# Four layers of a small network in two sequence halves: half a step apart instead of side by side, with the rotations on VectorE and the tables spread over the layers

**Profiler page.** The page is one execution under the profiler, slowest core; times in us unless marked ns, Lnnn a source line. Parts: engine busy times, 40 slices in busy tenths (PEclk is TensorE's granted clock), DMA queues, the critical chain, the costliest instruction groups (busy, mean ns, idle before and its releaser), DMA issues.

```text
span 1628.7 us, 24955 instructions
## 1 busy us (share of the span) xinstructions
PE 1502.6 (92%) x9524; PEld 810.7 (50%) x9524; DVE 1062.1 (65%) x1803; ACT 808.1 (50%) x1433; POOL 342.0 (21%) x247
## 2 busy tenths in 40 slices
PE   3677788998899999999999999999998999999996
PEld 1243365443367433333333333333344888888885
DVE  6844465431666799999999999999046424252424
ACT  1223322115333588888888888888921222222221
POOL 6344410011100266656663000000000000000000
PEclk8758898999999899999999999999999999999998
DMA  8000020129684644444444333330266101010010
GB/s 282 5 0 6 6 78 1 52 110 260 192 267 180 156 100 100 100 100 100 100 101 74 62 62 62 62 62 10 60 180 202 52 1 52 1 37 16 1 52 26
DMA packets 90359, 137.13 MB, mean 84 GB/s; under 512 B 9920, under 2 KB 53056, under 8 KB 90240
## 3 DMA queue, kind: packets, MB, share of 16 engines
q1 hardware_dynamic: 83192, 110.09, 26.8%
q0 software_dynamic: 6912, 25.17, 5.3%
q10 hardware_dynamic: 136, 0.28, 0.1%
HBM read 92.52 MB, written 42.99 MB: 83 GB/s over the span
## 4 chain that ended last, share of the span: by engine, by line
PE 47%; DVE 27%; issue 18%; POOL 3%; DMA 2%; SPq 1%; ACT 1%; DVEq 0%; POOLq 0%; ACTq 0%
DVE mx L994 20%; PE psum L1501 11%; PE psum L1514 6%; PE psum L1440 4%; PE psum L1313 3%; PE psum L1301 3%; PE psum L1480 3%; PE psum L1355 2%; PE psum L1426 2%; PE psum L1344 2%; PE psum L1346 2%; PE psum L1345 2%; POOL rstd L560 1%; PE psum L1217 1%; PE psum L1246 1%
## 5 line engine op out<-in xcount | busy, mean ns | idle before, releaser
L994 DVE TENSOR_REDUCE mx<-psum 128x1 f32<-128x512 f32 x1024 | 636.4, 685 | 60.4 <-PE psum L1313 60.3
L747 ACT ACTIVATE probs<-psum 128x512 f32<-128x512 f32 x1024 | 554.2, 597 | 81.8 <-PE psum L1426 51.9
L1313 PE MATMUL psum<-kst,qst 48*128 48x512 f32 x1024 | 376.9, 455 | 9.3 <-DVE mx L994 9.1
L1426 PE MATMUL psum<-qst,kst 50*128 50x512 f32 x1024 | 375.0, 456 | 0.0
L1440 PE MATMUL psum<-probs,vg 128*32 128x256 f32 x4096 | 328.5, 393 | 0.0
L1313 PEld LDWEIGHTS psum<-kst,qst 48*128 48x128 f32 x1024 | 152.4, 185 | 228.6 <-issue 194.2
L1501 PE MATMUL psum<-x3h,tern_sb 128*128 128x512 f32 x512 | 199.3, 389 | 0.8 <-DVE x3l L1121 0.8
L1501 PE MATMUL psum<-x3l,tern_sb 128*128 128x512 f32 x512 | 199.2, 389 | 0.0
L1440 PEld LDWEIGHTS psum<-probs,vg 128*32 128x32 f32 x4096 | 81.1, 108 | 177.2 <-issue 97.8
L1426 PEld LDWEIGHTS psum<-qst,kst 50*128 50x128 f32 x1024 | 155.6, 185 | 20.5 <-ACT probs L747 10.4
L632 POOL TENSOR_TENSOR rstd<-varr,mhalf 128x4 f32<-128x4 f32 x8 | 8.1, 1012 | 742.7 <-DVE varr L1108 742.7
(11 more groups left out here) (191 smaller groups left out, 1607.2 us busy)
## 6 DMA issues: line engine op xcount, KB each, us to landing
qk_dram<-parts SPq DMA_DIRECT2D x16, 1024.0 KB, 4.2
wabs<-tern POOLq DMA_DIRECT2D x24, 512.0 KB, 5.5
qst<-qk_dram SPq DMA_DIRECT2D x96, 128.0 KB, 5.0
kst<-qk_dram SPq DMA_DIRECT2D x96, 128.0 KB, 7.5
wraw<-tern POOLq DMA_DIRECT2D x24, 512.0 KB, 3.8
v_dram<-vpad SPq DMA_DIRECT2D x16, 512.0 KB, 3.3
vg<-v_dram SPq DMA_DIRECT2D x16, 512.0 KB, 6.9
x1t<-x_feat SPq DMA_DIRECT2D x4, 1024.0 KB, 10.2
```

Source lines behind the costliest of these rows:

```text
L747: nc.scalar.activation(probs[GH * (kt % 2) + 2 * p + r][:, a * HALF:a * HALF + HALF], psum[:, score_bank(c, e), :], ACT.Exp, scale=DK ** - ...
L994: nc.vector.tensor_reduce(mx[c % 2][:, j, qt, a:a + 1], psum[:, max_bank(c, m), :], AX.X, ALU.max).then_inc(mx_read, 2)
L1313: mm(psum[:, max_bank(c, m), :], qst[c % 3][k, p, P * qt:P * qt + P], kst[c % 3][k, p, a * HALF:a * HALF + HALF], start=True, stop=True).t ...
L1426: mm(psum[:, score_bank(c, e), :], kst[c % 3][k, p, P * kt:P * kt + P], qst[c % 3][k, p, a * HALF:a * HALF + HALF], start=True, stop=True) ...
```

**Timings so far.**

| what | value |
|---|---|
| median of 3 runs | 1628.73 us (1625.52 to 1629.63) |
| the profiled execution's own time | 1630.5 us |
| its span in the profile | 1628.7 us |
| TensorE (PE) busy | 1502.6 us (92%) |
| VectorE (DVE) busy | 1062.1 us (65%) |
| ScalarE (ACT) busy | 808.1 us (50%) |
| GpSimd (POOL) busy | 342.0 us (21%) |

**Computes.**

```python
DEPTH, DIM, DFF, VOCAB = (4, 64, 256, 512)
h = jnp.einsum('blv,dv->bld', x, Win) + bin
def body(h, p):
    y = jax.nn.silu(layernorm(h, l1w, l1b))
    y = sconv(y, pr + 1j * pi, lr + 1j * li)   # powers of a complex number along the sequence
    h = h + y * scl
    y = layernorm(h, l2w, l2b)
    y = jax.nn.silu(jnp.einsum('bld,fd->blf', y, w1) + b1_)
    y = jnp.einsum('blf,df->bld', y, w2) + b2_
    return (h + y, None)
h, _ = jax.lax.scan(body, h, xs)
h = layernorm(h, lnl_w, lnl_b)
return jnp.einsum('bld,vd->blv', h, Wout) + bout
```

**Change tried.** Half 1 runs about a quarter of a layer behind half 0: the work of the halves is issued interleaved on every engine, half 1's feed-forward part of a layer beside half 0's first layernorm of the next. Four banks of PSUM that held one half's feed-forward columns each are now shared by the halves. The products with sin (im_in, im_p) go from GpSimd to VectorE. Before the layers all tables are made to 64 columns; layer 0's is completed alone, the others' in the layers, with the last two steps' products by sin on ScalarE. The weights of all four layers are loaded at the start. GpSimd adds the output bias to single tiles, three for each layer and four behind the last, instead of four tiles at once. The output projection takes the tiles of half 0 first.

The diff, cut to its core (new lines; those that they replace are in the kernel above):

```diff
-        ps_f = [[psum[:, 4 + 2 * s + k, :] for k in range(2)] for s in range(2)]
+        ps_f = [[psum[:, 4 + 2 * c + b, :] for b in range(B)] for c in range(FC)]
...
+        QUARTERS = (0, 2, 1, 3)
+        tile_at = lambda n: 4 * QUARTERS[n // 4] + n % 4
+        proj_bank = lambda n: (0, 2)[n % 2] if n < NT // 2 else (1, 3, 0, 2)[n % 4]
+        TABLES_FOR = {(9, 0): 5, (8, 1): 8, (9, 1): 10, (8, 2): 12, (9, 2): 14, (8, 3): 16, (9, 3): 18}
...
+            for b in range(B):
+                sp.dma_start(w1t[DH * b:DH * b + DH, :, :], w1.rearrange("i d f -> d i f")).then_inc(ld_w, 16)
+            sp.dma_start(w2t[:, :, :, :], w2.rearrange("i (c f) d -> f i c d", c=FC)).then_inc(ld_w, 16)
             for b in range(B):
...
+            def bias_tiles(n0, n1):
+                for t in map(tile_at, range(n0, n1)):
+                    nc.gpsimd.tensor_tensor(xres[:, t, :], xres[:, t, :], pr[:, R_BOUT:R_BOUT + D], ALU.add).then_inc(xres_biased, 1)
             pool.wait_ge(ld_const, 48)
...
+            for i in range(NL):
+                for n in (2 * i, 2 * i + 1):
+                    for s in range(2):
+                        ln_rstd(n, s)
+                if i == 0:
+                    pool.wait_ge(ld_xres, 16)
+                pool.wait_ge(z_ready[1], 2 * i + 2)
+                bias_tiles(3 * i, 3 * i + 3)
             for s in range(2):
                 ln_rstd(2 * NL, s)
+            bias_tiles(3 * NL, NT)
...
+            def hidden_l0(i, s):
                 for c in range(FC):
+                    act.wait_ge(up_done[s], FC * i + c + 1)
+                    nc.scalar.activation(g[s][:, c, :, :], psum[:, 4 + 2 * c:6 + 2 * c, :], ACT.Silu, bias=pc[:, Q_B1 + i * FC + c:Q_B1 + i * FC + c + 1]).then_inc(g_ready[s], 1)
+            def table_products(k, l):
+                n = 2 ** k
+                act.wait_ge(table_in, TABLES_FOR[k, l])
+                nc.scalar.activation(ta[:, 0:n], sin[:, l, 0:n], ACT.Identity, scale=unit[:, 1, k, l:l + 1]).then_inc(products, 1)
+                nc.scalar.activation(tb[:, 0:n], sin[:, l, 0:n], ACT.Identity, scale=unit[:, 0, k, l:l + 1]).then_inc(products, 1)
+            first_h(0)
+            square(0, 0)
+            copy_centered(0, 0)
...
+            square(0, 1)
+            copy_centered(0, 1)
+            first_norm(0, 0)
+            table_products(9, 0)
+            for i in range(NL):
+                if i > 0:
+                    square(2 * i, 0)
+                    hidden_l0(i - 1, 1)
+                    copy_centered(2 * i, 0)
+                    if i == 1:
+                        table_products(8, 1)
+                    first_norm(i, 0)
+                    if i == 1:
+                        table_products(9, 1)
+                    square(2 * i, 1)
+                    copy_centered(2 * i, 1)
+                    square(2 * i + 1, 0)
+                    first_norm(i, 1)
+                else:
+                    first_norm(i, 1)
+                    square(2 * i + 1, 0)
+                copy_centered(2 * i + 1, 0)
+                if 0 < i < NL - 1:
+                    table_products(8, i + 1)
+                second_norm(i, 0)
+                square(2 * i + 1, 1)
+                hidden_l0(i, 0)
+                copy_centered(2 * i + 1, 1)
+                if 0 < i < NL - 1:
+                    table_products(9, i + 1)
+                second_norm(i, 1)
+            square(2 * NL, 0)
+            hidden_l0(NL - 1, 1)
+            copy_centered(2 * NL, 0)
             for s in range(2):
+                if s == 1:
...
+            def extend(k, l):
+                n = 2 ** k
+                lower = lambda table: table[:, l, 0:n]
+                upper = lambda table: table[:, l, n:2 * n]
+                unit_of = lambda r: unit[:, r, k, l:l + 1]
+                nc.vector.scalar_tensor_tensor(upper(cos), lower(cos), unit_of(0), ta[:, 0:n], ALU.mult, ALU.subtract).then_inc(table_in, 1)
+                nc.vector.scalar_tensor_tensor(upper(sin), lower(cos), unit_of(1), tb[:, 0:n], ALU.mult, ALU.add).then_inc(table_in, 1)
+            def extend_alone(k, l):
+                if k < 8:
+                    dve.wait_ge(power_chain, 1 + 5 * k + 6 * (k // 3))
+                else:
+                    dve.wait_ge(table_in, 2)
+                n = 2 ** k
+                nc.vector.tensor_scalar(ta[:, 0:n], sin[:, l, 0:n], unit[:, 1, k, l:l + 1], None, ALU.mult)
+                ts(tb[:, 0:n], sin[:, l, 0:n], unit[:, 0, k, l:l + 1], None, ALU.mult, ALU.bypass)
+                extend(k, l)
+            def extend_with_products(k, l):
+                dve.wait_ge(products, 2 * PRODUCT[k, l])
+                extend(k, l)
+            for k in range(6):
                 double(k, 0, NL)
             dve.wait_ge(func_ready, 1)
...
+            for i in range(NL):
+                nc.vector.tensor_scalar(cscl[:, i, :], center, pc[:, Q_SCL + i:Q_SCL + i + 1], None, ALU.mult).then_inc(cscl_ready, 1)
...
+            def rotate_in(i, s):
+                sl = slice(s * HALF, s * HALF + HALF)
+                dve.wait_ge(table_in, (5 if s == 0 else 7) if i == 0 else TABLES_FOR[8 + s, i] + 2)
+                dve.wait_ge(y_ready[s], i + 1)
+                nc.vector.tensor_tensor(re_in[s][:, :], cos[:, i, sl], y[s][:, :], ALU.mult).then_inc(dve_chain, 1)
+                nc.vector.tensor_tensor(im_in[s][:, :], sin[:, i, sl], y[s][:, :], ALU.mult).then_inc(dve_chain, 1)
+                ch.n += 2
...
+            def rotate_re(i, s):
+                dve.wait_ge(dve_chain, ch.n - 1)
+                nc.vector.tensor_tensor(re_p[s][:, :], cos[:, i, s * HALF:s * HALF + HALF], zr[s][:, :], ALU.mult).then_inc(re_p_ready[s], 1)
+            def rotate_im(i, s):
+                dve.wait_ge(dve_chain, ch.n)
+                nc.vector.tensor_tensor(im_p[s][:, :], sin[:, i, s * HALF:s * HALF + HALF], zi[s][:, :], ALU.mult).then_inc(im_p_ready[s], 1)
+            def add_scan(i, s):
+                dve.wait_ge(centered[s], 2 * i + 2)
+                dve.wait_ge(im_p_ready[s], i + 1)
+                tt(re_p[s][:, :], re_p[s][:, :], im_p[s][:, :], ALU.add)
+                nc.vector.scalar_tensor_tensor(h[:, s, :], re_p[s][:, :], pc[:, Q_SCL + i:Q_SCL + i + 1], h[:, s, :], ALU.mult, ALU.add).then_inc(h_ready[s], 1)
+            def add_ffn(i, s):
+                dve.wait_ge(h_ready[s], 2 * i + 2)
+                dve.wait_ge(down_done[s], i + 1)
+                nc.vector.scalar_tensor_tensor(h[:, s, :], ps_c[s], pc[:, Q_B2 + i:Q_B2 + i + 1], h[:, s, :], ALU.add, ALU.add).then_inc(h_ready[s], 1)
...
             def layer(i):
                 if i == 0:
+                    double(6, 0, 1)
+                    ln_var(0, 0)
+                    extend_alone(7, 0)
+                    square_unit(8)
+                    extend_alone(8, 0)
+                    ln_var(0, 1)
+                    ln_scale(0, 0)
+                    square_unit(9)
+                else:
+                    ln_var(2 * i, 0)
+                    add_ffn(i - 1, 1)
+                    if i == 1:
+                        extend_with_products(8, 1)
+                    ln_scale(2 * i, 0)
+                rotate_in(i, 0)
+                scan_re(i, 0)
+                if i > 0:
+                    ln_var(2 * i, 1)
+                scan_im(i, 0)
+                rotate_re(i, 0)
                 if i == 0:
+                    ln_scale(0, 1)
+                rotate_im(i, 0)
                 if i == 0:
+                    extend_with_products(9, 0)
+                else:
+                    if i == 1:
+                        extend_with_products(9, 1)
+                    ln_scale(2 * i, 1)
+                add_scan(i, 0)
+                rotate_in(i, 1)
+                ln_var(2 * i + 1, 0)
+                scan_re(i, 1)
+                scan_im(i, 1)
+                rotate_re(i, 1)
+                ln_scale(2 * i + 1, 0)
+                rotate_im(i, 1)
+                add_scan(i, 1)
+                if i == 0:
+                    double(6, 1, NL)
+                elif i < NL - 1:
+                    extend_with_products(8, i + 1)
+                ln_var(2 * i + 1, 1)
+                add_ffn(i, 0)
+                ln_scale(2 * i + 1, 1)
+                if i == 0:
+                    double(7, 1, NL)
+                    nc.vector.memset(w(14), 0.0).then_inc(table_in, 1)
+                elif i < NL - 1:
+                    extend_with_products(9, i + 1)
...
+            def keep_h(i, s):
+                pe.wait_ge(hc_copied[s], 2 * i + 1)
+                mm(ps_c[s], center, h[:, s, :], start=True, stop=False)
+            def center_scan(i, s):
+                if s == 0:
+                    pe.wait_ge(cscl_ready, i + 1)
+                pe.wait_ge(re_p_ready[s], i + 1)
+                mm(ps_c[s], cscl[:, i, :], re_p[s][:, :], start=False, stop=False)
+                pe.wait_ge(im_p_ready[s], i + 1)
```

(203 more changed lines are left out.)

68 lines of the change are left out of this document (22 added, 46 removed).

**Effect.** New time over old: 0.9919, so faster.

The changed kernel took 1614.73 us (median of 20 runs, 1607.51 to 1633.98), the kernel before 1628.61 us (20 runs). The ratio is 0.9919, with a 95% interval from 0.9895 to 0.9944: faster by about 13 us, a third of the 37 us that were forecast.

A forecast was written before the change was run, and what follows sets the result against it. The prediction took one long dependency through all engines, with both halves at the same point, to bound the first network's layers. Its terms, 13 + 20 + 4 = 37 us less, gave about 1592 us, range 1574 to 1612.

The forecast's parts named there:

- 34 to 35 us a layer: Layers 1 to 3 with the halves skewed: 34 to 35 us each, saving 13, 4 and 3 us, together 20.
- The rotations: In each layer, on VectorE: four products more, but no cases like the 1.75 us product; VectorE stays near 20 us.
- about 4 us: Behind the last layer: half 0's tiles start the output projection earlier, for about 4 us.
- layer 0: Layer 0 with its start: 13 us less, as the 12.4 us doubling shrinks and the tables ahead get shorter.
- The slower way, queues that block one another,: All four layers: interleaved queues block, clock stays 0.62, about 48 us each, 27 us more, 1643 us; slower had chance 0.08.

**Why the gain was a third of what was forecast.**

**The main cause of the 13 us is the tables.** With the halves side by side as they were and only the last two table steps of layers 1 to 3 spread over the layers, the kernel took 1614.56 us, the whole change 1614.73 us. So the tables suffice, and all the rest of the change brings nothing on balance: what it gains early it loses later. In the kernel before, the last step held VectorE for 12.4 us inside layer 0, and TensorE stood idle for 5.3 us ahead of layer 1. With the tables alone moved that idle time was 0.3 us, and layer 1 began 6.8 us earlier. Of these only 2.0 us were gained inside layer 0, where layer 1's own table steps still held VectorE for 8.2 us; 4.8 us were gained ahead of it, because GpSimd's small products, beside a table step for all four layers at once, had kept its first power until 36.5 us, and now let it begin at 31.7.

**About half of the tables' gain seems to be TensorE's clock.** In the kernel before, TensorE's first product of layer 1, and the stretches ahead of it and behind it (the third number from the end is the granted clock, the first behind the length is TensorE's busy time):

```profile
79.05 3.78 PE L1205 MATMUL psum<-h,cst 128*128 128x512 f32 x4 [5.31 <-DVE h L898]
```
```profile
71.00:79.00 8.00, 2.73 (x14) 0.70 (x12) 7.86 (x7) 1.12 (x1) 0.00 (x0) 0.96 0.10 25
79.00:87.00 8.00, 7.68 (x26) 5.49 (x28) 1.18 (x4) 2.17 (x4) 2.33 (x2) 0.50 0.00 0
```

The granted clock behind that wait was 0.50 to 0.52 in three of layer 1's first four stretches of 8 us, the lower of its two levels (1.2 of 2.4 GHz), and the layer took 48.3 us, with TensorE busy for 38.7 of them. With the tables alone moved the layer had 0.87 and took 38.4 us, 9.9 us less, with TensorE busy for 28.3 us on as many products. That is half of the 18.9 us by which the projection behind the layers began earlier. These are one profiled execution each, and no run changed the clock alone, so the half is an estimate. The Trainium skill ("TensorE: Matmul & The Clock Gate", What's actually happening) says that the throttled clock is the default and activity releases it; the trace agrees in that the low clock follows the idle time, but from 79 to 87 us the clock stayed at 0.50 although TensorE was busy for 7.68 of the 8 us.

**Wrong: "34 to 35 us a layer" under the skew.** This step took it that the halves, set apart, would overlap down to little more than TensorE's own 28 to 30 us of work, and it was to bring 20 us in layers 1 to 3. Layers 2 and 3 took 37.6 us each, where they had 38.7 and 37.2, so no gain at all; layer 1 gained 7.1 us, less than the tables alone brought. The chain is what sets a layer: it passes through all four layernorms (two halves, two each), each with its power on GpSimd and its spreading on TensorE. With every power computed twice a layer grew from 37.6 to 44.4 us at an equal clock, four powers' 1.7 us in full. Side by side the two halves' powers queue up on GpSimd, and four stood in the chain there too. So the skew exchanged two rows of two powers for one row of four: in layer 2 they took 7.0 us of the chain before and 8.4 after. The prediction read GpSimd as less busy than VectorE; it was busy for 17.45 us of layer 2, VectorE for 17.43.

Two more parts of the row can be seen in the trace of the changed kernel. The first is TensorE's queue. In layer 2, half 0's scan products had their last input at 114.6 us, but TensorE began them at 116.8, behind half 1's spreading, which had waited for its power:

```profile
113.92 0.68 DVE L966 TENSOR_TENSOR im_p<-sin,zi 128x512 f32<-128x512 f32 x1
...
114.91 1.98 PE L1352 MATMUL psum<-cst,rstd 128*64 128x128 f32 x16 [3.26 <-POOL rstd L561]
116.81 2.08 PE L1363 MATMUL psum<-re_p,cscl 128*128 128x512 f32 x2
```

The second is the clock: behind TensorE's idle times of 3.3 and 3.7 us in layer 2 it fell to 0.50 and 0.54, and the same spreading took 1.98 us there and 1.12 us at the two other places.

```profile
107.00:112.00 5.00, 3.96 (x28) 2.39 (x28) 3.16 (x5) 1.90 (x3) 0.00 (x0) 1.00 0.01 3
114.90:120.60 5.70, 5.69 (x21) 3.30 (x22) 0.69 (x1) 0.00 (x0) 0.00 (x0) 0.50 0.00 0
```

Another order on TensorE was not tried, so what either part costs a layer stays open. On ScalarE and VectorE a half's wait behind the other costs nothing: with half 1's SiLU and rotation put ahead of half 0's work the layers stayed at 37.5 and 37.6 us.

**The rotations: right in kind, without a gain that can be seen.** Half 1's first rotation takes 0.69 us on VectorE, where it had 1.75 beside GpSimd's product. But VectorE, busy for about 20 of 37.6 us, was not the bound. And beside VectorE's scans two of the four powers now take 2.55 us, 1.65 alone. No run moved the rotations by themselves.

**Wrong in sign: "about 4 us" from an earlier output projection.** Against the kernel before it began 23.4 us earlier, but half 0's tiles hardly ran ahead: half 0's values were ready at 184.3 us, and TensorE began the projection at 189.9, behind half 1's last spreading; half 1's values were ready at 191.5. Then the stretch to the main projection grew from 43.1 to 48.3 us: half 0's tiles may use only two banks of PSUM, the second group of four waits in TensorE's queue for VectorE, and the transposes behind it came 5.4 us late. With four banks for that group the stretch was 44.6 us, 3.7 us less. So what skew, rotations and the shorter start bring (the projection begins at 189.9 us, 194.4 with the tables alone) is lost here: the main projection begins at 238.2 us, and at 237.4 with the tables alone.

**Right, and more than forecast: layer 0.** 13 us were forecast for it and its start; the halves end it 20.7 and 12.0 us earlier, 16.3 on the mean. About 9 us of that lie ahead of the layer: half 0's first normalized values come at 31.2 us, where they came at 40.3.

**The sum.** Forecast were 13 us for layer 0, 20 for the layers and 4 for the projection. The profiled executions show 16.3, then 7.1 up to the begin of the projection, 5.2 lost between the projections and 2.3 behind them, 15.9 in all.

**The slower way, queues that block one another,** came true in part: in the projection for 5.2 us, and in the layers as TensorE's queue above shows, without making layers 2 and 3 longer than before. The 27 us forecast for it did not come.

**What to carry to other kernels.**

Before two streams are set apart in time, follow one of them through the chain and count the links that both must pass one after the other. In this kernel four powers with their spreadings stood there in either order, so the skew changed their order and not the length, and the busy share of the busiest engine was no estimate of the new period. Work that nobody needs yet can cost more than its own time where it stands in the chain: here it also slowed GpSimd beside it and, as it seems, left TensorE at the low clock behind the wait. When work is made ready earlier, look at what the next stage's queue holds in front of it, buffers first.

**What the runs showed of the hardware.**

A power on GpSimd of 128x8 values took 1.64 us alone and 2.54 us beside VectorE's scans. Two GpSimd products of 128x4 values took 2.31 us beside VectorE's 128x1024 products and 0.70 beside its 128x256 products. The Trainium skill ("GPSIMD Engine Reference", Specifications) says that GpSimd's interfaces to SBUF are shared with VectorE and that VectorE's instructions with two inputs there contend; the traces agree, in both directions (a VectorE product of two 128x512 inputs took 0.69 us alone and 1.75 us beside GpSimd's).

A long piece in the chain need not be a long wait: three bias additions stood there with 4.6 us, and with them moved away layer 2 was 0.3 us shorter, because the next link was ready only 0.6 us before they ended.
